# Dividing the attention context by its softmax sums: in each unit, or once for all head groups

## The chip, the cores and the metric

The kernel runs on one core of a Trainium2 chip. The metric is device time in microseconds (us) of one execution; several executions are made and their median is compared. The engines are named as in the profile: PE is TensorE's matmul, PEld its weight load, DVE is VectorE, ACT is ScalarE, POOL is GpSimd, SP is SyncE (which here issues DMAs). L1278 means line 1278 of the kernel before.

## The reference, cut to what matters

The program is a hybrid layer: linear attention, an expert layer, softmax attention, the same expert layer again, each added to x (2 batches of 1024 rows, 128 wide). The part around the change is the softmax attention with 16 heads of width 8:

```python
q = (x @ Wq + bq).reshape(B, S, N_HEADS, D_K).transpose(0, 2, 1, 3)
...
scores = jnp.einsum('bhqd,bhkd->bhqk', q, k) * scale
attn = jax.nn.softmax(scores, axis=-1)
context = jnp.einsum('bhqk,bhkd->bhqd', attn, v)
context = context.transpose(0, 2, 1, 3).reshape(B, S, D)
output = context @ Wo + bo
y = x + output
```

A layer norm of y follows, and then the second expert layer.

## The kernel before, in words

The attention is one block of instructions, `attend` (L1046 to L1307), followed by another, `output` (L1373 on). A block ends only when every engine has reached its end, so the first instruction of `output` waits for the slowest engine of `attend`.

In `attend` the work is cut into 16 units: 4 head groups of 4 heads each, and in each group 4 units (`UNITS`), a unit being 512 queries (`QH`) against the 1024 keys of their batch. A unit has 8 steps over key tiles (`KT`). The generators `schedule` and the lists `opening` and `closing` write out one order of work, and PE, DVE and ACT each walk that same list and do their own part of every item. The first head group is unrolled, the two middle ones are one hardware loop of two iterations, and the last is unrolled again, then `closing`.

The items are:

- "score" (L1320): PE multiplies 128 keys with 512 queries into one of three PSUM banks, and ACT takes the exponential (L1295) into `probs`.
- "max" (L1333): PE makes scores of the unit after, 128 queries by 512 keys, two of them to one pair of banks, and DVE reduces the pair to row maxima (L1264) in `halves`. There are 16 such pairs in a unit. DVE has a ring of two pairs of banks. Before the first matmul of a pair PE waits until the pair before the previous one has been read (`dve_drained`, L1330).
- "values" (L1365): PE adds probabilities times values into one bank. A column of ones beside the values, column 8 of the 9 used of each head, makes the softmax sum.
- "shift" (L1270), and "rows" (L1343, L1300): the row maxima of the next unit are combined, split in three on POOL (L1220 to L1229), turned and loaded by DMA beside the queries.
- "context" (L1305): when a unit's values are all added, ACT copies the bank to `ctxT`. It stands in step 1 of the next unit.
- "turn" (L1351, in step 2 of the next unit): PE transposes `ctxT` in four pieces into one of DVE's two bank pairs. There each query has 4 heads of 32 columns, of which 8 are the context and the ninth is the sum. On DVE it is two instructions: a reciprocal of 4 query tiles x 4 heads = 16 sums (L1276), a wait for it on DVE itself (L1277), and the multiplication of 4 x 4 x 8 = 128 numbers into `ctxb` (L1278), which then counts up `dve_drained` and so frees the bank pair for a max tile.

In the last head group there is no unit after the last, so DVE has no more max tiles from the middle of the unit before the last on. POOL adds two bias rows there (L1254, L1255). `closing` does the last values, the last context and the last turn.

`output` begins with transposes of `ctxb` on PE (L1436), a copy on ACT (L1419), the product with Wo on PE (L1452), and on DVE the addition of the residual and the statistics for the norm (L1383, L1388), four groups of four tiles. Then PE gets 30 matmuls that only keep it busy (L1456, shown at line 82), and the router for the second expert layer follows.

Of the kernel before, what the change touches and what calls it, by code (L numbers as in the profile page):

```python
# [9 lines left out]
ALU = mybir.AluOpType  # L10
AX_X = mybir.AxisListType.X

P = 128
BATCH, SEQ = 2, 1024
NT = BATCH * SEQ // P
# [5 lines left out]
HEADS, DK = 16, 8  # L21
HG = 4
# [9 lines left out]
UNITS = BATCH * SEQ // QH  # L32
KT = SEQ // P
QT = QH // P
# [26 lines left out]
def hybrid_layer(nc, x, a_wq, a_wk, a_wv, a_wo, a_bo, b_wq, b_bq, b_wk, b_bk, b_wv, b_bv, b_wo, b_bo,  # L61
                 b_gamma, b_beta, router_w, router_b, w1, w2, consts, out):
    with ExitStack() as ctx:
        def sb(name, shape, dt=F32):
            return ctx.enter_context(nc.sbuf_tensor(name, shape, dt))

        def sem(name):
            return ctx.enter_context(nc.semaphore(name))

        def own(stack):  # L70

            return lambda name, shape, dt=F32: stack.enter_context(nc.sbuf_tensor(name, shape, dt))
# [783 lines left out]
        def softmax_attention(stack, router):  # L856
            sb = own(stack)
            ctxb = sb("ctxb", [P, NT, P])
# [187 lines left out]
            def attend(sb):  # L1046
# [6 lines left out]
                shift_parts = sb("shift_parts", [P, QT, HG, PARTS], BF16)  # L1053
                shift_rows = sb("shift_rows", [HG * PARTS, 2, QH], BF16)
                ctxT = sb("ctxT", [P, QH])
                rden = sb("b_rden", [P, 2, QT, HG])
                shift_in = [sem(f"shift_in{s}") for s in range(UNITS)]
                v_staged = [sem(f"v_staged{b}") for b in range(BATCH)]
                act_filled, act_drained, dve_filled, dve_drained, values_done = (
                    sem(f"at_{n}") for n in ("af", "ad", "df", "dd", "values"))  # L1060
                shift_ready, shift_link, parts_ready = sem("sh_ready"), sem("sh_link"), sem("sh_parts")
                ctxT_ready, rden_ready, v_clear = (sem(f"cx_{n}") for n in ("T", "rden", "vclear"))
# [5 lines left out]
                ACT_RING, DVE_RING, VALUE_BANK = 3, 2, banks[7]  # L1068
# [5 lines left out]
                def schedule(first, last):  # L1074

                    for s in range(UNITS):
                        for kt in range(KT):
                            ahead = s + 1 if kt < KT // 2 else s + 2  # L1080
                            tile = (kt + KT // 2) % KT * PER_STEP
                            if kt == 1 and (s or not first):
                                yield "context", s - 1, 0, 0
                            for j in range(HG):

                                yield "score", s, kt, j
                                if not (last and ahead >= UNITS):
                                    yield "max", ahead, tile + j // 2, 1 - j % 2
                                if kt == KT // 2 and j == 1 and not (last and s == UNITS - 1):
                                    yield "shift", s + 1, 0, 0  # L1090
                                if j % 2 == 0:
                                    continue
                                if kt:
                                    yield "values", s, kt - 1, j // 2
                                elif s or not first:
                                    yield "values", s - 1, KT - 1, j // 2
                                if kt == 2 and j == 1 and (s or not first):
                                    yield "turn", s - 1, 0, 0
                            if kt == 5 and not (last and s == UNITS - 1):
                                yield "rows", s + 1, 0, 0  # L1100

# [5 lines left out]
                opening += [("shift", 0, 0, 0), ("rows", 0, 0, 0)]  # L1107
                opening += max_tiles(1, 1, MAX_TILES // 2)
                closing = [("values", UNITS - 1, KT - 1, half) for half in range(2)]
                closing += [("context", UNITS - 1, 0, 0), ("turn", UNITS - 1, 0, 0)]  # L1110

                def numbered(work, to_act, to_dve):


                    out, scored = [], {}
                    start = to_act
                    for kind, s, a, j in work:
                        if kind in ("score", "rows"):
                            out.append((kind, s, a, j, to_act))
                            to_act += 1  # L1120
                            if kind == "score":
                                scored[s, a] = to_act
                        elif kind in ("max", "turn"):
                            out.append((kind, s, a, j, to_dve))
                            to_dve += kind == "turn" or j == 0
                        else:
                            out.append((kind, s, a, j, scored.get((s, a), start)))
                    return out, to_act, to_dve

                opening, to_act, to_dve = numbered(opening, 0, 0)  # L1130
                first_group, to_act, to_dve = numbered(schedule(True, False), to_act, to_dve)
                middle_group, act_end, dve_end = numbered(schedule(False, False), to_act, to_dve)
                GROUP_ACT, GROUP_DVE = act_end - to_act, dve_end - to_dve
# [3 lines left out]
                closing, _, _ = numbered(closing, act_end, dve_end)  # L1137

                def in_group(work, i, repeat=1):

                    for kind, s, a, j, place in work:
                        size, ring = ((GROUP_DVE, DVE_RING) if kind in ("max", "turn") else (GROUP_ACT, ACT_RING))
                        slot = place % ring
                        if ring == ACT_RING:
                            bank = banks[slot]
                        else:
                            bank = psum[:, ACT_RING + 2 * slot:ACT_RING + 2 * slot + 2, :]
                        place = repeat * size + (place - size) if ring == DVE_RING else place + (repeat - 1) * size
                        yield kind, i + s // UNITS, s % UNITS, i * UNITS + s, a, j, place, bank

                def rounds(eng, step):

                    for w in in_group(opening, 0):
                        step(*w)
                    for w in in_group(first_group, 0):
                        step(*w)
                    with eng.Fori(1, HGROUPS - 1) as i:
                        for w in in_group(middle_group, i, i):
                            step(*w)
                    for w in in_group(last_group, HGROUPS - 1):  # L1160
                        step(*w)
                    for w in in_group(closing, HGROUPS - 1):
                        step(*w)

                def positive(n):
                    return not isinstance(n, int) or n > 0

                with nc.Block() as block:
# [88 lines left out]
                    @block.vector  # L1257
                    def _(dve):
                        def step(kind, i, s, u, a, j, place, bank):
                            if kind == "max" and j == 0:  # L1260

                                dve.wait_ge(dve_filled, place + 1)
                                qt, pair, half = a // HG, a % HG // 2, a % 2
                                dve.tensor_reduce(halves[:, s % 2, half, qt, 2 * pair:2 * pair + 2],  # L1264
                                                  bank, AX_X, ALU.max, negate=True).then_inc(dve_drained, 1)
                            elif kind == "shift":

                                dve.wait_ge(dve_drained, MAX_TILES - 1 + u * (MAX_TILES + 1) if positive(u)
                                            else MAX_TILES)
                                dve.tensor_tensor(shift[:, s % 2], halves[:, s % 2, 0], halves[:, s % 2, 1], ALU.min  # L1270
                                                  ).then_inc(shift_ready, 1)
                            elif kind == "turn":

                                dve.wait_ge(dve_filled, place + 1)
                                turned = bank[:, 0, :].rearrange("p (q h d) -> p q h d", q=QT, h=HG)
                                dve.reciprocal(rden[:, s % 2], turned[:, :, :, DK]).then_inc(rden_ready, 1)  # L1276
                                dve.wait_ge(rden_ready, u + 1)  # L1277
                                dve.tensor_tensor(ctxb[:, QT * s:QT * (s + 1), bass.ds(i * HG * DK, HG * DK)]  # L1278
                                                  .rearrange("p q (h d) -> p q h d", h=HG),
                                                  turned[:, :, :, 0:DK],  # L1280
                                                  rden[:, s % 2].unsqueeze(3).broadcast_to([P, QT, HG, DK]), ALU.mult
                                                  ).then_inc(dve_drained, 1)

                        rounds(dve, step)

# [175 lines left out]
            with ExitStack() as inner:  # L1461
                attend(own(inner))
# [35 lines left out]
```

## Time and profile before

| what | value |
|---|---|
| three executions | 655.68, 660.28, 661.21 us; median 660.28 |
| the profiled execution | 661.01 us, of which the span from first to last instruction is 659.2 us |
| mean granted TensorE clock in it | 0.901 of full speed |
| busy in the span | PE 84%, DVE 72%, ACT 64%, POOL 19% |
| first and last turn on DVE | 237.5 us and 532.6 us from the span's start |

Times inside the profile are microseconds from the span's start. An instruction's busy time is its own; the idle time noted behind it is that of its engine just before it, with what ended that wait. In the timeline, neighbouring instructions of one kind are merged into one row, and their count stands behind the x.

### The profile page before, as it was taken

Reading aid. Unit: us, or ns where it says so; the run is one execution under the profiler, and the core shown is the slowest. Engines: PE = TensorE matmul, PEld = TensorE weight load, DVE = VectorE, ACT = ScalarE, POOL = GpSimd, SP = SyncE. Lnnn points to the kernel's source line nnn. Section 1 sums busy time; section 2 is a strip of 40 time slices with the busy share of each in tenths; the row PEclk is TensorE's granted clock in tenths of the full one; section 3 lists DMA queues with packets and bytes.
Section 4 is the critical chain, followed back from the end, with each engine's and each line's share of the span. In section 5 each row is a group of like instructions: output and inputs, shape, how many; then the busy total and the mean of one; then the engine's idle time right before and its main releaser. Section 6 shows DMA issues by size and latency. Waiting matters only on the chain. (4 is left out here: it accounts for less than half of the span.)

```text
span 659.2 us, 14421 instructions
## 1 busy us (share of the span) xinstructions
PE 554.1 (84%) x4919; PEld 293.9 (45%) x4920; DVE 472.0 (72%) x872; ACT 424.8 (64%) x764; POOL 125.3 (19%) x184
## 2 busy tenths in 40 slices
PE   3994999928255999999999899999999988499992
PEld 2883799924101222222222222222222255379991
DVE  6876344448598999999999699999995046634443
ACT  2225555505403899999898689889999945466650
POOL 1000566610100000000000000000004103056751
PEclk9995899977755999999999799999999996599997
DMA  6902111121560001000010000100000000211114
GB/s 179 340 2 64 33 46 45 45 80 54 177 219 31 3 13 38 14 23 18 15 37 15 18 23 14 37 14 28 12 3 2 1 2 0 65 33 48 48 45 139
DMA packets 32605, 33.35 MB, mean 51 GB/s; under 512 B 4006, under 2 KB 27366, under 8 KB 32550
## 3 DMA queue, kind: packets, MB, share of 16 engines
q1 hardware_dynamic: 29606, 26.57, 13.0%
q0 software_dynamic: 2944, 6.04, 3.6%
q8 instruction: 37, 0.61, 0.4%
q14 instruction: 18, 0.15, 0.1%
HBM read 19.89 MB, written 12.45 MB: 49 GB/s over the span
## 5 line engine op out<-in xcount | busy, mean ns | idle before, releaser
L1264 DVE TENSOR_REDUCE halves<-psum 128x2 f32<-128x1024 f32 x256 | 295.4, 1219 | 21.5 <-PE psum L1333 20.3
L1295 ACT ACTIVATE probs<-psum 128x512 f32<-128x512 f32 x512 | 274.6, 595 | 38.6 <-PE psum L1320 32.4
L1333 PE MATMUL psum<-kst,qst 48*128 48x512 bf16 x512 | 153.8, 412 | 22.5 <-DVE halves L1264 11.3
L1365 PE MATMUL psum<-probs,vst 128*32 128x256 f32 x2048 | 166.5, 397 | 7.4 <-ACT ctxT L1305 6.0
L1320 PE MATMUL psum<-qst,kst 51*128 51x512 bf16 x512 | 159.2, 391 | 5.2 <-issue 2.8
L792 PE MATMUL psum<-f_xT,f_w_now 128*128 128x128 f32 x736 | 90.1, 276 | 1.7 <-DVE f_xT L706 0.9
L1365 PEld LDWEIGHTS psum<-probs,vst 128*32 128x32 f32 x2048 | 41.0, 108 | 110.2 <-issue 58.7
L792 PEld LDWEIGHTS psum<-f_xT,f_w_now 128*128 128x128 f32 x736 | 85.9, 192 | 2.5 <-DVE f_xT L706 1.3
L1320 PEld LDWEIGHTS psum<-qst,kst 51*128 51x128 bf16 x512 | 34.0, 94 | 108.4 <-ACT probs L1295 89.6
L734 ACT ACTIVATE f_w_now<-w_sb 128x1024 f32 x46 | 48.4, 1056 | 29.1 <-PE psum L792 15.0
L817 POOL DMA_INDIRECT f_xin<-h_rows,f_source x46 | 44.5, 968 | 116.2 <-DVE f_dest L676 89.8
L692 DVE COPY f_xT<-psum 128x128 f32<-128x128 f32 x44 | 12.8, 292 | 68.5 <-PE psum L780 68.5
L1220 POOL TENSOR_TENSOR shift_parts<-shift,once 128x16 bf16<-128x16 f32 x16 | 3.6, 228 | 302.8 <-DVE shift L1270 302.8
L745 ACT ACTIVATE f_up<-psum 128x512 f32<-128x512 f32 x46 | 27.5, 597 | 37.5 <-PE psum L792 37.5
L831 POOL DMA_INDIRECT ys<-f_yout,f_dest x46 | 45.3, 985 | 24.7 <-DVE f_yout L703 24.7
L804 PE MATMUL psum<-w_sb,f_gated 128*128 x368 | 48.8, 276 | 0.1
L1333 PEld LDWEIGHTS psum<-kst,qst 48*128 48x128 bf16 x512 | 31.3, 95 | 38.8 <-DVE halves L1264 26.2
L804 PEld LDWEIGHTS psum<-w_sb,f_gated 128*128 128x128 f32 x368 | 44.7, 192 | 0.4 <-issue 0.4
L82 PE MATMUL psum<-before_bf,ones_bf 128*128 128x512 bf16 x66 | 22.8, 510 | 14.0 <-PEq L612 14.0
L699 DVE TENSOR_TENSOR f_gated<-psum,f_up 128x512 f32<-128x512 f32 x46 | 31.5, 685 | 3.1 <-PE psum L792 3.1
L1300 ACT ACTIVATE shift_rows<-psum 12x512 bf16<-12x512 bf16 x16 | 9.4, 586 | 26.1 <-PE psum L1343 26.1
L1276 DVE RECIPROCAL b_rden<-psum 128x16 f32<-128x16 f32 x16 | 4.0, 250 | 29.0 <-PE psum L1351 29.0
(190 smaller groups left out, 475.2 us busy)
## 6 DMA issues: line engine op xcount, KB each, us to landing
w_sb<-L_ffn_w SPq DMA_DIRECT2D x1, 4096.0 KB, 14.3
qst<-q_parts SPq DMA_DIRECT2D x64, 48.0 KB
kst<-k_parts SPq DMA_DIRECT2D x32, 96.0 KB
h_rows<-H SPq DMA_DIRECT2D x8, 256.0 KB, 2.3
work<-ys SPq DMA_DIRECT2D x8, 256.0 KB, 3.7
q_parts<-parts SPq DMA_DIRECT2D x4, 384.0 KB, 3.1
k_parts<-parts SPq DMA_DIRECT2D x4, 384.0 KB, 3.2
X<-L_attn_a_x SPq DMA_DIRECT2D x2, 512.0 KB, 4.5
```

What stands on the lines that cost most here:

```text
L699: dve.tensor_tensor(gated[:, s, :], banks[2 * s + 1][:], up[:, s, :], ALU.mult).then_inc(gated_ready, 1)
L734: act.activation(w1_now[:, s, :], w1_sb[:, bass.ds(e, 1), :].rearrange("p a n -> p (a n)"), ACT.Copy).then_inc(w1_ready, 1)
L745: act.activation(up[:, s, :], banks[2 * s][:], ACT.Silu).then_inc(up_ready, 1)
L792: last = pe.matmul(banks[2 * s + half][:, j * P:(j + 1) * P], w1_now[:, s, at:at + P], xT[:, s, :], start=True, stop=True)
L804: last = pe.matmul(Y_BANKS[1 - s][:, 0:P], gated[:, 1 - s, j * P:(j + 1) * P], w2_sb[:, bass.ds(e, 1), j, :].rearrange("p a n -> p (a n)") ...
L817: pool.indirect_dma_start(xin[:, n % 2, :], None, h_dram, bass.IndirectOffsetOnAxis(source[:, n:n + 1], 0)).then_inc(xin_ready[n % 2], 16)
L831: pool.indirect_dma_start(ys_dram, bass.IndirectOffsetOnAxis(dest[:, n - 2:n - 1], 0), yout[:, n - 2, :], None).then_inc(y_out, 16)
L1264: dve.tensor_reduce(halves[:, s % 2, half, qt, 2 * pair:2 * pair + 2], bank, AX_X, ALU.max, negate=True).then_inc(dve_drained, 1)
L1295: act.activation(probs[:, a % 4, j, :], bank, ACT.Exp, scale=SCALE).then_inc(act_drained, 1)
L1320: pe.matmul(bank, kst[at:at + ROWS, b, j // 2, a * P:(a + 1) * P], qst[at:at + ROWS, s, j // 2, :], start=True, stop=True).then_inc(act_fi ...
L1333: last = pe.matmul(bank[:, j, :], qst[at:at + PROWS, s, pair, qt * P:(qt + 1) * P], kst[at:at + PROWS, b, pair, half * 512:(half + 1) * 51 ...
L1365: last = pe.matmul(VALUE_BANK[32 * h:32 * (h + 1), cols], vst[:, b, a, h, :], probs[:, a % 4, h, cols], start=(a + j == 0), stop=(a + j == ...
```

## The change: what it does

In each unit the turn on DVE is now one `tensor_copy`: it takes the 9 columns of each head, context and sum, as they are from PSUM into a new SBUF tile `ctxraw` (16 tiles x 16 heads x 9). A new item "norm" does the division for many tiles at once, for all 16 heads: a wait until the copies are written, one reciprocal over the sums, a wait for that on DVE itself, and then one multiplication per four tiles (64 groups of 8 = 512 numbers in a partition). It stands twice: for tiles 0 to 11 in the last unit, right behind the turn of the unit before it, and for tiles 12 to 15 at the very end, behind the last turn. PE, ACT, POOL and SP do what they did.

```diff
-                rden = sb("b_rden", [P, 2, QT, HG])
+                rden = sb("b_rden", [P, NT, HEADS])
+
+                ctxraw = sb("ctxraw", [P, NT, HEADS, DK + 1])
...
                                 if kt == 2 and j == 1 and (s or not first):
                                     yield "turn", s - 1, 0, 0
+                                    if last and s == UNITS - 1:
+                                        yield "norm", 0, 0, UNITS - 1
...
-                closing += [("context", UNITS - 1, 0, 0), ("turn", UNITS - 1, 0, 0)]
+                closing += [("context", UNITS - 1, 0, 0), ("turn", UNITS - 1, 0, 0),
+                            ("norm", 0, UNITS - 1, UNITS)]
...
-                        elif kind in ("max", "turn"):
+                        elif kind in ("max", "turn", "norm"):
                             out.append((kind, s, a, j, to_dve))
-                            to_dve += kind == "turn" or j == 0
+                            to_dve += kind == "turn" or kind == "max" and j == 0
...
                                 turned = bank[:, 0, :].rearrange("p (q h d) -> p q h d", q=QT, h=HG)
-                                dve.reciprocal(rden[:, s % 2], turned[:, :, :, DK]).then_inc(rden_ready, 1)
-                                dve.wait_ge(rden_ready, u + 1)
-                                dve.tensor_tensor(ctxb[:, QT * s:QT * (s + 1), bass.ds(i * HG * DK, HG * DK)]
-                                                  .rearrange("p q (h d) -> p q h d", h=HG),
-                                                  turned[:, :, :, 0:DK],
-                                                  rden[:, s % 2].unsqueeze(3).broadcast_to([P, QT, HG, DK]), ALU.mult
-                                                  ).then_inc(dve_drained, 1)
+                                dve.tensor_copy(ctxraw[:, QT * s:QT * (s + 1), bass.ds(i * HG, HG), :],
+                                                turned[:, :, :, 0:DK + 1]).then_inc(dve_drained, 1)
+                            elif kind == "norm":
+
+                                dve.wait_ge(dve_drained, place)
+                                lo, hi = QT * a, QT * j
+                                dve.reciprocal(rden[:, lo:hi], ctxraw[:, lo:hi, :, DK]).then_inc(rden_ready, 1)
+                                dve.wait_ge(rden_ready, 1 + a // (UNITS - 1))
+                                for t in range(lo, hi, QT):
+                                    dve.tensor_tensor(ctxb[:, t:t + QT, :].rearrange("p q (h d) -> p (q h) d", d=DK),
+                                                      ctxraw[:, t:t + QT, :, 0:DK].rearrange("p q h d -> p (q h) d"),
+                                                      rden[:, t:t + QT, :].rearrange("p q h -> p (q h)").unsqueeze(2)
+                                                      .broadcast_to([P, QT * HEADS, DK]), ALU.mult)
```

## Rows read from the trace of the kernel before

**Rows 1.** Windows of the attention; columns: length, busy us of PE, PEld, DVE, ACT, POOL, clock, DMA

```profile
335.00:355.00 20.00, 19.36 (x204) 5.90 (x203) 19.20 (x20) 18.16 (x35) 1.29 (x5) 1.00 0.10 29
...
515.00:535.00 20.00, 16.89 (x167) 6.14 (x164) 1.10 (x4) 15.34 (x30) 0.00 (x0) 1.00 0.01 2
```

**Rows 2.** Timeline of DVE around a turn in the loop: start, us, instruction [idle before]

```profile
313.58 2.36 DVE L1264 TENSOR_REDUCE halves<-psum 128x2 f32<-128x1024 f32 x2 [0.24 <-PE psum L1333]
315.86 0.25 DVE L1276 RECIPROCAL b_rden<-psum 128x16 f32<-128x16 f32 x1
316.25 0.29 DVE L1278 TENSOR_TENSOR ctxb<-psum,b_rden 128x128 f32 x1
316.67 3.49 DVE L1264 TENSOR_REDUCE halves<-psum 128x2 f32<-128x1024 f32 x3
```

**Rows 3.** Timeline of PE around the same turn

```profile
312.91 0.60 PE L1333 MATMUL psum<-kst,qst 48*128 48x512 bf16 x2
315.12 0.66 PE L1351 MATMUL psum<-tab,ctxT 128*128 128x128 f32 x4
316.00 0.48 PE L1333 MATMUL psum<-kst,qst 48*128 48x512 bf16 x2
317.11 0.60 PE L1333 MATMUL psum<-kst,qst 48*128 48x512 bf16 x2
```

**Rows 4.** Timeline around a turn in the unrolled first group, DVE, then PE

```profile
237.48 0.25 DVE L1276 RECIPROCAL b_rden<-psum 128x16 f32<-128x16 f32 x1
237.76 0.29 DVE L1278 TENSOR_TENSOR ctxb<-psum,b_rden 128x128 f32<-128x128 f32 x1
238.30 3.49 DVE L1264 TENSOR_REDUCE halves<-psum 128x2 f32<-128x1024 f32 x3 [0.24 <-PE psum L1333]
...
237.62 0.39 PE L1333 MATMUL psum<-kst,qst 48*128 48x512 bf16 x2
```

**Rows 5.** Timeline around the turn behind the clock's fall, DVE, then PE

```profile
382.12 0.29 DVE L1278 TENSOR_TENSOR ctxb<-psum,b_rden 128x128 f32 x1 [0.18 <-DVE b_rden L1276]
382.33 3.48 DVE L1264 TENSOR_REDUCE halves<-psum 128x2 f32<-128x1024 f32 x3
...
381.57 0.60 PE L1333 MATMUL psum<-kst,qst 48*128 48x512 bf16 x2
```

**Rows 6.** Timeline of DVE and PE at the end of the attention

```profile
517.97 0.26 DVE L1276 RECIPROCAL b_rden<-psum 128x16 f32<-128x16 f32 x1 [14.42 <-PE psum L1351]
532.57 0.26 DVE L1276 RECIPROCAL b_rden<-psum 128x16 f32<-128x16 f32 x1 [14.02 <-PE psum L1351]
532.86 0.29 DVE L1278 TENSOR_TENSOR ctxb<-psum,b_rden 128x128 f32<-128x128 f32 x1
...
533.48 1.06 PE L1436 MATMUL psum<-tab,ctxb 128*128 128x128 f32 x8 [0.95 <-PEq L1168]
```

**Rows 7.** Groups by line on DVE: prices of like instructions (busy us, mean ns | idle)

```profile
L692 DVE COPY f_xT<-psum 128x128 f32<-128x128 f32 x44 | 12.8, 292 | 68.5 <-PE psum L780 68.5
L431 DVE COPY level<-psum 1x256 f32<-1x256 f32 x1 | 0.4, 412 | 0.9 <-PE psum L547 0.9
L389 DVE RECIPROCAL rden<-rden 128x2 f32<-128x2 f32 x8 | 1.3, 166 | 0.3
L195 DVE RECIPROCAL rstd<-ln_a 128x16 f32<-128x16 f32 x5 | 1.3, 253 | 3.7 <-ACT ln_a L205 3.7
L938 DVE TENSOR_TENSOR rest<-full,parts 128x512 f32<-128x512 f32 x8 | 5.5, 688 | 4.6 <-ACT parts L978 3.6 <-ACT parts L982 1.0
```

**Rows 8.** Windows of the output block (columns as in the first group)

```profile
533.00:536.00 3.00, 2.27 (x18) 2.06 (x19) 0.16 (x2) 1.09 (x2) 0.00 (x0) 1.00 0.03 8
545.00:548.00 3.00, 1.04 (x5) 0.29 (x3) 0.22 (x1) 3.00 (x9) 1.27 (x1) 1.00 0.00 0
557.00:560.00 3.00, 3.00 (x14) 2.25 (x13) 1.11 (x6) 0.33 (x2) 0.00 (x0) 0.50 0.00 0
```

**Rows 9.** Timeline of the output block: PE's transposes at either clock, and DVE's last wait

```profile
535.79 0.60 PE L1436 MATMUL psum<-tab,ctxb 128*128 128x128 f32 x4
558.79 1.06 PE L238 MATMUL psum<-tab,X 128*128 128x128 f32 x4
563.39 0.18 DVE L617 SCALAR_TENSOR_TENSOR shiftn<-mean,rstd 128x16 f32<-128x16 f32 x1 [4.81 <-PEq L1377]
```

More of the change, by code:

```diff
@@ L1141, in in_group @@
                     for kind, s, a, j, place in work:
-                        size, ring = ((GROUP_DVE, DVE_RING) if kind in ("max", "turn") else (GROUP_ACT, ACT_RING))
+                        size, ring = ((GROUP_DVE, DVE_RING) if kind in ("max", "turn", "norm") else (GROUP_ACT, ACT_RING))
                         slot = place % ring
```

## The prediction

> **What bounds the kernel now.** I read the windows first, then the timelines of DVE and PE around single turns, then the end of the attention block. In a window in the middle of the attention PE is busy 19.36 of 20 us, DVE 19.20 and ACT 18.16, at full clock [rows 1]. Three engines are near full, so the share of busy time doesn't say which one sets the pace, and a cut on DVE could be worth everything or nothing. The question has to be asked where the cut is made: what ends the wait of the instruction behind the turn?
>
> In the loop the turn takes DVE from 315.86, the reciprocal, to 316.67, the next max reduction: 0.81 us, of which the two instructions are 0.25 + 0.29 [rows 2]. The reader should set that 316.67 beside PE's row. PE starts the matmuls of that max tile at 316.00, and DVE starts on them 0.67 us later [rows 2, 3]. The same distance stands at a tile for which DVE is known to have waited: matmuls at 312.91, reduction at 313.58, with 0.24 us of idle noted as ended by PE [rows 2, 3]. Again 0.67. In the unrolled group, where the multiplication comes sooner behind the reciprocal, DVE is idle behind the turn for 0.24 us until PE, and the distance is 238.30 - 237.62 = 0.68 [rows 4]. So the reduction behind a turn starts when PE's tile is ready; DVE's turn has ended before, at 316.54 in the loop and at 238.05 in the unrolled group. I looked at the 14 turns that have max tiles behind them: 13 show this. One doesn't, just behind a stretch of low clock: the multiplication ends at 382.41, and the reduction starts 0.76 us behind its matmuls [rows 5].
>
> And why is PE no earlier? Its matmuls at 316.00 wait for the other of DVE's two bank pairs, that is for the reduction ahead of the turn, which ends at 313.58 + 2.36 = 315.94 [rows 2]. The turn's own bank pair is asked for by the next tile only, at 317.11, 0.57 us after the multiplication ended [rows 2, 3]. Nobody waits for the turn. In that stretch PE, its ring of two and the reduction ahead set the pace.
>
> At the end it is different. From the middle of the last unit but one DVE has nothing but turns: it idles 14.42 us before one and 14.02 us before the last [rows 6]. The last turn is on the path: its multiplication ends at 533.15, and PE's first transpose of the next block starts at 533.48, after 0.95 us of waiting for the end of the block [rows 6].
>
> **The change part by part.**
>
> *Sixteen turns become copies.* Removed are a reciprocal of about 0.25 us, a multiplication of 0.29 and the wait between them [rows 2]. Added is a copy of 144 numbers in a partition from PSUM. A copy of 128 costs 292 ns and one of 256 costs 412 [rows 7]; between them, 292 + 16/128 x 120 = 307 ns. The ends are 0.29 and 0.41 us, the second if the steps of 9 and 32 cost something. I take 0.31. In 13 of 14 turns the end of DVE's work moves from 0.68 (loop) or 0.57 us behind its start to 0.31, and the next reduction still waits for PE: gain nothing. What covers a slower copy is the same wait, up to 0.13 us more than today in the loop (316.54 to 316.67). At the odd turn the reduction can come 0.76 - 0.67 = 0.09 us sooner. The sum of all is 0 to -0.1 us; I take 0. PE, which asks for the bank at 317.11, doesn't notice either.
>
> *The first norm, tiles 0 to 11.* It is queued on DVE behind the turn of the last unit but one, at about 518.3. It has one wait for its own copy, a reciprocal of 12 x 16 = 192 and three multiplications of 512. Nothing stands behind it on DVE but the last turn at 532.57 [rows 6]. Reciprocals cost 166 ns for 2 numbers and 253 for 16 [rows 7], so 6.2 ns per further number: 253 + 176 x 6.2 = 1.34 us. A multiplication of 512 is 0.688 us [rows 7], three are 2.06. With the waits about 3.5 us, ending near 521.8, over 10 us before the last turn. It costs nothing. If that cover were gone it would cost those 3.5 us.
>
> *The second norm, tiles 12 to 15.* This is on the path. Before, from the start of the last reciprocal to the end of the multiplication: 533.15 - 532.57 = 0.58 us [rows 6]. After: copy 0.31, wait 0.03 (the gap between the two instructions now: 532.86 - 532.83 [rows 6]), reciprocal of 4 x 16 = 64 sums, wait 0.03, multiplication of 512 numbers 0.69. The reciprocal of 64 isn't in the trace. If it cost what its fixed part costs it would be 0.25; by the slope between 2 and 16 it is 0.253 + 48 x 0.0062 = 0.55 [rows 7]; proportional to its length it would be 1.01. I take 0.55, since the slope is far over the 120 ns / 128 = 0.94 ns per number of the copies [rows 7], so that this operation does pay per number. The sum is 0.31 + 0.03 + 0.55 + 0.03 + 0.69 = 1.61, less 0.58: **+1.0 us**. The bounds are 0.29 + 0.06 + 0.25 + 0.69 - 0.58 = +0.7 and 0.41 + 0.06 + 1.01 + 0.69 - 0.58 = +1.6. All of it passes on, because the block ends with it and PE starts from there.
>
> The Trainium skill speaks of this operation: "VectorE: DVE Perf Modes", section "First, the fixed hardware budget", says that a reciprocal is an iterated division with a repeat count of 8. Read as 8 cycles of 0.96 GHz per number, this would be 8.3 ns against 6.2 by the rows: an estimate of 0.253 + 48 x 0.0083 = 0.65 us, and +1.1 in the sum.
>
> **Against the median.** The profiled execution took 661.01 us, 0.7 above the median of 660.28; in its own terms the forecast is 662.0, and beside the median 661.3.
>
> **The rivals.**
>
> *DVE sets the pace, and its cut counts.* For it: DVE is busy 19.20 of 20 us [rows 1]. If the reduction could follow the copy at once, each of 14 turns would give 0.81 - 0.31 = 0.5 us, 7.0 together; less 1.0 at the end, 660.3 - 6.0 = 654.3. Against it is the 0.67 us distance to PE's matmuls, with and without noted idle [rows 2 to 4]. The same page of the Trainium skill, section "Rules for kernel authors", would side with this rival: chained instructions on VectorE are to be made fewer. The rows agree that the turn gets shorter, but not that the time does.
>
> *The clock falls at the block's end: slower.* PE now idles 0.95 us there [rows 6]; it would idle about 2.0, right behind other waits for the last context. The clock is 1.00 (2.4 GHz) in that window today, and 0.50 (1.2 GHz) later in the block, after the window 545 to 548 in which PE was busy 1.04 of 3 us [rows 8]. If it fell at 534, four transposes would cost 1.06 instead of 0.60 us [rows 9], and I take the same for four products. On the way to the first addition that is 2 x 0.46 = 0.9. Behind it PE would need 2.1 us per group against 0.69 + 4 x 0.2 = 1.5 of DVE: 0.6 for each of three groups, 1.8. Together +2.7: 664.0. Against it: shorter waits do nothing today, and PE works densely on both sides. It decides from the point where the wait is long enough to drop the clock.
>
> *The later fall of the clock goes away.* At 557 to 560 PE runs at half clock [rows 8], and DVE's last wait in the block, 4.81 us, is for PE [rows 9]. If at full clock all of it went but the 0.33 us that a block's end takes (533.15 to 533.48 [rows 6]), that would be 4.5: 661.3 - 4.5 = 656.8. One of the three executions before took 655.68, which is about that much below the others, so this may come and go by itself. A shift of 1 us ahead of it could change how often.
>
> **How the numbers follow.** The forecast, attention unchanged and +1.0 us at the end, has a chance of 0.70; the later fall gone 0.14; the clock falling at the block's end 0.08; DVE setting the pace 0.06; others 0.02. The forecast's own range is 661.0 to 661.9 by the bounds, and some 660 to 663 with the spread of the runs. The range given reaches to the two clock cases: 655.9 to 663.8. About 1% (6.6 us) can be told from no change by a measurement of this kernel. Faster by more needs DVE's whole gain, or the later fall gone on one side only of the comparison: 0.05. Slower by more has no single mechanism that reaches it, but the two kernels could meet different clocks: 0.05. Within 1%: 0.90.
>
> **What would show it right or wrong.** Right: the copy near 0.31 us with an idle wait for PE behind it, the reduction again 0.67 us behind its matmuls, first and last turn still 295.1 us apart, the first norm done by 522, and 1.6 us from the last copy's start to the end of the last multiplication. Wrong: turns closer together (DVE did set the pace), a reciprocal of 64 far from 0.55 us, or a clock below 1.00 at 534 to 540.

## The result and the profile after

The change made the kernel slower: 665.48 us median against 660.16, 11 executions of each, ratio 1.007 with a 95% interval of 1.0047 to 1.0092. That is 3.1 to 6.1 us, where +1.0 was forecast. A second comparison (below, the changed kernel again) gave 663.99 against 659.99, ratio 1.0067 [1.0039, 1.0095].

The profiled execution after took 666.32 us, its span is 664.5, and its mean clock 0.902 against 0.901. The mean hides what happened; it has to be read by place.

First the turn in the loop, in the timeline of DVE and then of PE, the answer to [rows 2] and [rows 3]:

```profile
318.23 0.31 DVE L1281 COPY ctxraw<-psum 128x144 f32 x1
318.97 1.23 DVE L1269 TENSOR_REDUCE halves<-psum 128x2 f32<-128x1024 f32 x1 [0.43 <-PE psum L1344]
...
317.42 0.66 PE L1362 MATMUL psum<-tab,ctxT 128*128 128x128 f32 x4
318.30 0.48 PE L1344 MATMUL psum<-kst,qst 48*128 48x512 bf16 x2
```

The copy takes 0.31 us in place of the 0.68 us that the reciprocal, the wait and the multiplication took. Behind it DVE now idles 0.43 us until PE, and the reduction starts 318.97 - 318.30 = 0.67 us behind PE's matmuls, as before. Before, DVE idled 0.13 us there (316.54 to 316.67). So 0.30 of the 0.37 us that DVE saves show as more idle time; the other 0.07 is the turn, which here starts nearer to PE's matmuls.

Then the end of the attention, the answer to [rows 6], DVE ahead of PE:

```profile
519.65 1.35 DVE L1287 RECIPROCAL b_rden<-ctxraw 128x192 f32<-128x192 f32 x1
521.04 1.90 DVE L1290 TENSOR_TENSOR ctxb<-ctxraw,b_rden 128x512 f32<-128x512 f32 x3
533.91 0.31 DVE L1281 COPY ctxraw<-psum 128x144 f32<-128x144 f32 x1 [10.97 <-PE psum L1362]
534.25 0.55 DVE L1287 RECIPROCAL b_rden<-ctxraw 128x64 f32<-128x64 f32 x1
534.84 0.69 DVE L1290 TENSOR_TENSOR ctxb<-ctxraw,b_rden 128x512 f32<-128x512 f32 x1
539.26 0.69 DVE L1394 TENSOR_TENSOR work<-psum,H 128x512 f32<-128x512 f32 x1 [3.73 <-PE psum L1463]
...
531.43 1.07 PE L1376 MATMUL psum<-probs,vst 128*32 128x256 f32 x16 [0.60 <-ACT probs L1306]
533.21 0.66 PE L1362 MATMUL psum<-tab,ctxT 128*128 128x128 f32 x4 [0.72 <-ACT ctxT L1316]
535.84 1.07 PE L1447 MATMUL psum<-tab,ctxb 128*128 128x128 f32 x8 [1.97 <-PEq L1173]
537.15 2.08 PE L1463 MATMUL psum<-bw_sb,b_hT 128*128 128x128 f32 x8 [0.25 <-ACT b_hT L1430]
539.02 1.06 PE L1447 MATMUL psum<-tab,ctxb 128*128 128x128 f32 x4
541.03 0.60 PE L1447 MATMUL psum<-tab,ctxb 128*128 128x128 f32 x4
```

Rows of the same places in the kernel before, beside [rows 6] and [rows 9]:

```profile
535.99 0.69 DVE L1383 TENSOR_TENSOR work<-psum,H 128x512 f32<-128x512 f32 x1 [2.84 <-PE psum L1452]
...
531.88 0.66 PE L1351 MATMUL psum<-tab,ctxT 128*128 128x128 f32 x4 [0.72 <-ACT ctxT L1305]
534.79 1.16 PE L1452 MATMUL psum<-bw_sb,b_hT 128*128 128x128 f32 x8 [0.25 <-ACT b_hT L1419]
```

The first norm ends at 522.94 and hides in DVE's idle time. The second is on the path: from the copy's start to the end of the multiplication it is 535.53 - 533.91 = 1.62 us, where 0.58 was. PE now waits 1.97 us for the block's end. And then something new. The eight transposes right behind the wait still take 1.07 us, as before. But the first four products with Wo, at 537.15 (eight matmuls in the trace), take 2.08 us in place of 1.16, and four transposes take 1.06 us at 539.02 and 0.60 again at 541.03. PE runs at half speed from about 537 to past 540, and the first addition comes 3.73 us behind DVE's multiplication, not 2.84 (533.15 to 535.99).

The windows say so directly; the sixth column behind the length is the granted clock. In the kernel before it was 1.00 at 533 to 536 [rows 8] and in the two windows behind it, which stand below those of after.

```profile
533.00:536.00 3.00, 0.82 (x6) 0.61 (x7) 1.55 (x3) 0.16 (x1) 0.00 (x0) 1.00 0.00 0
536.00:539.00 3.00, 2.75 (x16) 2.51 (x16) 0.00 (x0) 1.09 (x2) 0.00 (x0) 0.67 0.02 5
539.00:542.00 3.00, 3.00 (x23) 3.00 (x22) 2.30 (x7) 0.93 (x2) 0.00 (x0) 0.76 0.01 3
542.00:545.00 3.00, 3.00 (x21) 2.09 (x20) 2.93 (x11) 1.55 (x2) 0.00 (x0) 1.00 0.01 3
...
580.00:585.00 5.00, 4.09 (x11) 1.27 (x9) 1.88 (x9) 3.00 (x3) 2.25 (x3) 0.50 0.10 26
585.00:590.00 5.00, 4.62 (x25) 4.38 (x26) 0.89 (x2) 1.94 (x3) 1.62 (x2) 0.68 0.09 13
```

```profile
536.00:539.00 3.00, 3.00 (x29) 3.00 (x28) 2.93 (x10) 1.82 (x3) 0.00 (x0) 1.00 0.01 3
539.00:542.00 3.00, 3.00 (x19) 1.56 (x18) 2.93 (x11) 0.66 (x1) 0.00 (x0) 1.00 0.00 0
```

The last two windows of after are the start of the second expert layer. Before, the clock there had already risen. The same two in the kernel before:

```profile
580.00:585.00 5.00, 3.85 (x30) 3.45 (x31) 1.18 (x3) 3.38 (x5) 1.88 (x2) 1.00 0.14 26
585.00:590.00 5.00, 5.00 (x47) 5.00 (x47) 2.36 (x6) 3.11 (x4) 2.92 (x3) 1.00 0.16 43
```

To compare profiles I cut each at the same marks. The columns are: A, first max reduction to first turn; B, first to last turn on DVE; C, last turn's start to the end of DVE's last instruction ahead of the block's end; D, from there to the first addition of the output block; E, to the first instruction of the expert layer on DVE (L617); F, to the experts' first copy of inputs (L706); G, to the end of the span. All in us, from the timelines.

| profile | A | B | C | D | E | F | G |
|---|---|---|---|---|---|---|---|
| before | 55.8 | 295.1 | 0.58 | 2.84 | 27.40 | 17.3 | 78.5 |
| after | 58.4 | 294.1 | 1.62 | 3.73 | 27.86 | 17.5 | 79.9 |

From C on the loss is 1.04 + 0.89 + 0.46 + 0.1 + 1.5 = 4.0 us, of the 5.3 us between the spans. The other 1.3 lie ahead of C in this pair of executions (A +2.5, B -1.0, and the first reduction itself came 0.25 us earlier), which has to be explained by itself.

### The profile page after: what moved, and what is told of

Same layout as the page of the kernel before. It is cut to its first block and busy times, and to the rows that moved or that the text cites. A ratio compares the mean times of both kernels' runs of the same rounds, so it can differ in the third digit from the quotient of the medians.

```text
span 664.5 us, 14409 instructions
## 1 busy us (share of the span) xinstructions
PE 556.6 (84%) x4919; PEld 296.2 (45%) x4920; DVE 473.4 (71%) x862; ACT 424.5 (64%) x764; POOL 125.3 (19%) x184
## 5 line engine op out<-in xcount | busy, mean ns | idle before, releaser
L792 PE MATMUL psum<-f_xT,f_w_now 128*128 128x128 f32 x736 | 91.7, 279 | 1.7 <-DVE f_xT L706 0.9
L792 PEld LDWEIGHTS psum<-f_xT,f_w_now 128*128 128x128 f32 x736 | 87.4, 195 | 2.6 <-DVE f_xT L706 1.4
L1281 DVE COPY ctxraw<-psum 128x144 f32<-128x144 f32 (+1 forms) x16 | 4.9, 304 | 25.4 <-PE psum L1362 25.4
```

The lines of the kernel that those rows point to most:

```text
L792: last = pe.matmul(banks[2 * s + half][:, j * P:(j + 1) * P], w1_now[:, s, at:at + P], xT[:, s, :], start=True, stop=True)
```

## The experiments

Two theories stood against each other. Theory 1: the loss is made at the end of the block, by the longer chain and by the clock, which falls behind PE's longer wait for it. Theory 2: the raw copies in the units cost something too, or disturb the clock in the attention (A and B speak for that at first sight).

**The last unit divided directly.** The other twelve heads of its tiles go with the first norm; the last turn divides its four heads from PSUM as before.

```diff
-closing += [("context", UNITS - 1, 0, 0), ("turn", UNITS - 1, 0, 0),
-            ("norm", 0, UNITS - 1, UNITS)]
+closing += [("context", UNITS - 1, 0, 0), ("turn", UNITS - 1, 1, 0)]
...
+                if a:
+                    t, h = QT * s, i * HG
+                    dve.reciprocal(rden[:, t:t + QT, h:h + HG], turned[:, :, :, DK]).then_inc(rden_ready, 1)
+                    dve.wait_ge(rden_ready, 3)
+                    dve.tensor_tensor(ctxb[:, t:t + QT, h * DK:(h + HG) * DK]
+                                      .rearrange("p q (h d) -> p q h d", h=HG),
+                                      turned[:, :, :, 0:DK],
+                                      rden[:, t:t + QT, h:h + HG].unsqueeze(3)
+                                      .broadcast_to([P, QT, HG, DK]), ALU.mult).then_inc(dve_drained, 1)
+                    return
...
-                dve.wait_ge(rden_ready, 1 + a // (UNITS - 1))
+                h = HEADS - HG
+                dve.reciprocal(rden[:, hi:NT, 0:h], ctxraw[:, hi:NT, 0:h, DK]).then_inc(rden_ready, 1)
+                dve.wait_ge(rden_ready, 2)
+                dve.tensor_tensor(ctxb[:, hi:NT, 0:h * DK].rearrange("p q (h d) -> p q h d", d=DK),
+                                  ctxraw[:, hi:NT, 0:h, 0:DK],
+                                  rden[:, hi:NT, 0:h].unsqueeze(3).broadcast_to([P, QT, h, DK]),
+                                  ALU.mult)
```

> The changed kernel, but the last unit's own four heads are divided straight from PSUM in the last turn as in the kernel before, and the other twelve heads of its tiles are divided with the first norm, in DVE's idle time. The end of the attention is then as long as before (0.58 us from the last reciprocal to the end of the multiplication), and the raw copies in the other 15 units stay. Theory 1, the loss is made at the end of the block (a chain 1.0 us longer, and PE's longer idle time there drops the clock): the time is that of the kernel before, 660.2 us, within 1. Theory 2, the raw copies in the units cost something that the profile does not show, or move PE's clock in the attention: it stays near the changed kernel, less the 1.0 us of the end, 664.4 us.

Measured: 661.37 us against 660.72, ratio 1.0013 [0.9988, 1.0039]. Fifteen of the sixteen turns are raw copies here, and nothing measurable is left of the loss: the interval ends at 663.3 us, below the 664.4 of theory 2. Its end, DVE and PE:

```profile
532.77 0.26 DVE L1282 RECIPROCAL b_rden<-psum 128x16 f32<-128x16 f32 x1 [10.20 <-PE psum L1377]
536.18 0.69 DVE L1409 TENSOR_TENSOR work<-psum,H 128x512 f32<-128x512 f32 x1 [2.83 <-PE psum L1478]
...
533.67 1.06 PE L1462 MATMUL psum<-tab,ctxb 128*128 128x128 f32 x8 [0.95 <-PEq L1172]
```

PE waits 0.95 us and the first addition waits 2.83, both as in the kernel before. The clock is 1.00 from 533 to 548. Theory 2 falls.

**PE kept busy while DVE divides.** The changed kernel, with one line at the end of PE's part of `attend`:

```diff
 rounds(pe, step)
+keep_busy(pe, banks[2], 7)
```

> The changed kernel with 7 more matmuls behind the last turn on PE (7 x 0.21 us, about 1.5 us), written to a bank that nobody reads, so that PE is not idle while DVE divides. Theory 1: the clock stays at 1.00 behind the block's end, the first addition of the output block again starts 2.8 us behind DVE's last multiplication instead of 3.7, and of the 5.3 us only the longer chain is left: 661 to 662.5 us. Theory 2: no effect, 665.5 us.

Measured: 661.38 us against 660.72, ratio 1.0012 [0.9995, 1.0030]. The timeline, DVE ahead of PE:

```profile
532.22 0.69 DVE L1290 TENSOR_TENSOR ctxb<-ctxraw,b_rden 128x512 f32<-128x512 f32 x1
535.73 0.69 DVE L1395 TENSOR_TENSOR work<-psum,H 128x512 f32<-128x512 f32 x1 [2.82 <-PE psum L1464]
...
531.09 1.67 PE L82 MATMUL psum<-before_bf,ones_bf 128*128 128x512 bf16 x7
533.22 1.06 PE L1448 MATMUL psum<-tab,ctxb 128*128 128x128 f32 x8 [0.46 <-PEq L1173]
```

DVE's chain is exactly as long as in the changed kernel, 1.62 us. Only PE's wait is filled, the clock stays at 1.00 from 530 to 548, and the first addition waits 2.82 us again. So the longer chain alone costs about the 1.0 us that was forecast (0.7 us by the medians, -0.3 to +2.0 by the interval), and the rest is the clock.

**The kernel before with a later end.** The reverse: the units stay as they were, and DVE gets work of no use behind its last multiplication, on a tile `spare` of its own: two instructions in one run and four in another, those behind the dots.

```diff
 rounds(dve, step)
+dve.reciprocal(spare[:, 0, 0:64], neg_ones[:, 0:64])
+dve.tensor_tensor(spare[:, 1, 0:400], tab[:, 0:400], tab[:, 0:400], ALU.add)
...
+dve.tensor_tensor(spare[:, 2, 0:400], tab[:, 0:400], tab[:, 0:400], ALU.add)
+dve.tensor_tensor(spare[:, 3, 0:400], tab[:, 0:400], tab[:, 0:400], ALU.add)
```

> The kernel before with two more DVE instructions behind its last multiplication, a reciprocal of 64 and an addition of 400 numbers in a partition on spare tiles, together about 1.1 us, as much as the change adds there. The units are untouched. Theory 1: the whole loss appears, 665 us, with a clock below 1.00 at the start of the output block. Theory 2: only the 1.1 us, 661.3 us.

> The kernel before with four DVE instructions behind its last multiplication, a reciprocal of 64 and three additions of 400 numbers, about 1.9 us more at the end; PE then waits some 2.8 us for the block's end. Theory 1: the clock falls there in nearly every execution, so 1.9 and the clock's 1.4 add to 664 to 665.5 us, and few executions are below 663. If the chain alone counted: 662.6 us.

Measured with two: 663.35 against 660.72, ratio 1.0044 [1.0022, 1.0066]. The chain grew by 0.89 us, the loss is 1.5 to 4.4 and 2.6 by the medians, so a part of it is not the chain. The windows of the output block:

```profile
539.00:542.00 3.00, 2.75 (x16) 2.51 (x15) 0.15 (x1) 1.08 (x2) 0.00 (x0) 0.67 0.03 8
542.00:545.00 3.00, 3.00 (x23) 3.00 (x22) 2.37 (x8) 1.15 (x2) 0.00 (x0) 0.76 0.00 0
```

The clock of 0.67 and 0.76 is that of the changed kernel, in a kernel whose units and division are those of before. PE's wait is 1.82 us here. The medians fall short of the 665 us expected; the executions spread from 660.65 to 669.31, which may mean that the clock does not fall in all of them, but only one was profiled.

Measured with four: 663.05 against 659.99, ratio 1.0050 [1.0027, 1.0074]. Here theory 1 expected 664 to 665.5 us and missed. The clock fell (0.67 and 0.76 in the windows from 533 to 539), but it cost less: the marks give C +1.85, D +1.04, E +0.02, F +0.1, G +0.2, together 3.2, beside 3.1 between the medians. In the changed kernel D, E and G give 2.8. Of the difference 0.3 us lie at the block's end: DVE's end comes later, and the clock was back before the second addition could be held up. The larger part, 1.2 us, lies in the expert layer, whose G is 78.7 here. What a fall costs depends on where the clock is back, and that was no part of my theory.

**Control: PE kept busy in the kernel before**, 4 matmuls at the same place.

> Control: the kernel before with 4 more matmuls behind the last turn on PE (about 0.85 us, inside the 0.95 us that PE waits there now). In the profile of before the clock does not fall at this place, so both theories expect no change: 660.2 us, within 0.6. If it is faster, the clock sometimes falls here in the kernel before too.

Measured: 661.34 against 660.72, ratio 1.0006 [0.9979, 1.0033]. The matmuls help only where there is a fall to prevent. They took 1.03 us, a little more than PE's wait had room for, and the first addition comes 0.2 us later (D 3.05).

**The changed kernel again**, timed once more and then profiled in two single executions; and two more profiles of the changed kernel with PE kept busy.

> The changed kernel unaltered, beside the same runs of the kernel before as the other three, to see how large its loss is on this chip and how its executions spread. Theory 1 (chain 1.0 us longer, clock falling in most executions): 663 to 666 us, ratio 1.004 to 1.009, and executions in two groups, near 661.5 without the fall and 664 or more with it. If only the chain counted: 661.7 us.

> One more profile of the changed kernel, to see how regular its clock is. Theory 1: the clock is below 1.00 for some 5 us behind the block's end (first addition 3.7 us behind the last multiplication), and if that fall also sets when the clock rises in the expert layer, the stretch from the experts' first copy to the end is again 79.9 to 80.2 us, as in the three earlier profiles with the fall and a like delay, and not 78.5. If the two have nothing to do with each other, either value comes.

> As the look before it: 3.7 us to the first addition, and 79.9 to 80.2 us for the experts if the fall sets their clock.

> One more profile of the changed kernel with 7 more matmuls behind the last turn. No fall at the block's end (2.8 us to the first addition); the experts' stretch was 80.2 us in its first profile and may be 78.5 here, as in most profiles without the fall.

> As the look before it: 2.8 us to the first addition; 78.5 or 80 us for the experts.

Measured: 663.99 against 659.99, ratio 1.0067 [1.0039, 1.0095]; the two groups of executions that I expected are not there, the twelve spread evenly from 661.93 to 666.50. The single executions took 664.56 and 664.41, those with PE kept busy 665.19 and 662.85, beside one execution of the kernel before of 661.79. One execution each says little of the time; they were made for their marks. The marks of all profiles with the router as it was (the two with more matmuls there follow):

| profile | A | C | D | E | G | clock falls at the block's end |
|---|---|---|---|---|---|---|
| before | 55.8 | 0.58 | 2.84 | 27.40 | 78.5 | no |
| last unit direct | 55.7 | 0.58 | 2.83 | 27.40 | 78.5 | no |
| before, PE kept busy | 56.6 | 0.58 | 3.05 | 27.40 | 78.7 | no |
| changed, PE kept busy | 56.7 | 1.62 | 2.82 | 27.39 | 80.2 | no |
| the same, second profile | 58.4 | 1.61 | 2.83 | 27.39 | 78.5 | no |
| the same, third profile | 55.6 | 1.62 | 2.82 | 27.39 | 79.0 | no |
| changed | 58.4 | 1.62 | 3.73 | 27.86 | 79.9 | yes |
| changed again | 55.6 | 1.62 | 3.73 | 27.88 | 80.0 | yes |
| changed, third profile | 55.5 | 1.62 | 3.74 | 27.83 | 80.1 | yes |
| changed, fourth profile | 55.8 | 1.62 | 3.73 | 27.96 | 80.1 | yes |
| before, two more on DVE | 58.4 | 1.47 | 3.62 | 28.06 | 80.2 | yes |
| before, four more on DVE | 55.5 | 2.43 | 3.88 | 27.42 | 78.7 | yes |

Three things follow. The fall is regular: it is in all four profiles of the changed kernel, in both with added work on DVE, and in none of the six others. PE's wait for the block's end is 1.82 to 2.78 us where it fell and at most 0.95 where it didn't. Second, column A: 58.4 comes in three profiles, one of them with the units of the kernel before, and 55.5 to 56.7 in all others, so the 2.5 us of the first pair are not the change's. Nor is the 1.0 us of B: it is 292.7 to 294.0 in the four other profiles with the units of before (those with added work on DVE or added matmuls) and 292.9 to 294.1 in the nine with raw copies, so the 295.1 of the first profile is the odd one. The 2.5 us of A are in the clock's first rise in the attention, which is at 0.70 to 0.85 from 220 to 230 in the three profiles and at 1.00 in all others; the windows show it, of after and then of before:

```profile
210.00:220.00 10.00, 9.75 (x56) 1.69 (x55) 7.68 (x8) 6.39 (x12) 0.00 (x0) 0.50 0.01 2
220.00:230.00 10.00, 10.00 (x100) 2.52 (x92) 8.68 (x9) 8.09 (x16) 0.90 (x4) 0.85 0.00 1
```

```profile
210.00:220.00 10.00, 9.75 (x64) 1.85 (x67) 8.57 (x8) 6.91 (x13) 0.00 (x0) 0.63 0.01 2
220.00:230.00 10.00, 10.00 (x112) 2.71 (x104) 10.00 (x11) 9.84 (x20) 0.90 (x4) 1.00 0.01 2
```

Third, column G: all four changed profiles have 79.9 to 80.1. The timeline of PE shows the first sixteen expert matmuls, of after and then of before:

```profile
584.92 3.61 PE L792 MATMUL psum<-f_xT,f_w_now 128*128 128x128 f32 x16 [0.45 <-DVE f_xT L706]
```

```profile
581.06 2.05 PE L792 MATMUL psum<-f_xT,f_w_now 128*128 128x128 f32 x16 [0.45 <-DVE f_xT L706]
```

They take 3.61 us in place of 2.05. That 1.5 us goes with the fall in five of six profiles, but it also came without it, in one of the six others here and in both with more matmuls in the router. So the expert layer's part of the loss is measured, and the 0.7 us left by the medians with PE kept busy speaks for the fall as its cause, but these profiles do not show it.

**More keep-busy matmuls in the router**, alone and with the last unit divided directly.

```diff
-keep_busy(pe, banks[4], 3)
+keep_busy(pe, banks[4], (0, 8, 4, 1)[g])
...
-keep_busy(pe, banks[4], 30)
+keep_busy(pe, banks[4], 41)
```

> The kernel before with more keep-busy matmuls in the router of the output block: 41 in place of 30 ahead of it (11 x 0.21 us, which fills the 2.6 us in which PE waits for the first x), and 8, 4 and 1 in place of 3, 3 and 3 between its groups. It sizes the third rival of the prediction, the fall of the clock there: if the clock stays at 1.00 through the router, up to 4.5 us go, 656 us. If the clock falls all the same, no change, 660.7 us, or a little slower.

> The raw copies in the units with the last unit divided directly, and the same keep-busy matmuls in the router as in the run beside it. If the copies in the units are neutral and the router's clock can be held, it equals the kernel before with the same matmuls, near 656 us; if the copies cost or save something with the clock held, the two differ by more than 1 us.

Measured: 657.75 and 658.09 against 659.99, ratios 0.9949 [0.9928, 0.9971] and 0.9951 [0.9919, 0.9984]. Both beat both kernels, and no difference between them can be measured: the raw copies are neutral here too. But 656 us was expected. In the profile of the first, the window of [rows 8] that had half clock, and DVE's wait of [rows 9]:

```profile
557.00:560.00 3.00, 1.06 (x8) 0.97 (x8) 1.96 (x10) 1.35 (x4) 0.00 (x0) 0.91 0.00 0
560.00:563.00 3.00, 0.78 (x10) 0.79 (x11) 1.95 (x8) 3.00 (x9) 0.00 (x0) 0.50 0.30 90
...
558.72 0.18 DVE L617 SCALAR_TENSOR_TENSOR shiftn<-mean,rstd 128x16 f32<-128x16 f32 x1 [0.80 <-PEq L1377]
```

Column E is 23.02 in place of 27.40 us, 4.38 gone; the wait went from 4.81 to 0.80. But G is 80.0, not 78.5: the clock falls all the same, between 557 and 563 in place of 548 to 551, and the first sixteen expert matmuls, at 576.46, take 3.71 us. A third of the gain is given back there.

## Why the prediction was wrong

Step by step, with what the prediction said of each.

- *What bounds the attention* was right. The reduction behind a turn waits for PE, 0.67 us before and after; the copy freed 0.37 us, 0.30 of which show as more idle time; the direct division of the last unit left 1.0013. The rival in which DVE sets the pace gave 654.3 us and is refuted. One sign asked for did not come: first and last turn are 294.1 us apart, not 295.1. That is not DVE's gain, since kernels with the units of before have 292.7 to 294.0 as well.
- *The prices of the instructions* were right. Copy 0.31 (0.31 expected), reciprocal of 64 0.55 (0.55, and not the 0.65 of the estimate with 8.3 ns per number), of 192 1.35 (1.34), multiplication 0.69, first norm done at 522.9, not by 522, in a profile whose last two turns come 1.3 us later, and far ahead of the turn at 533.9. The second norm's chain is 1.62 us (1.61).
- *"All of it passes on, because the block ends with it and PE starts from there"* is the step that failed. It is true of the 1.0 us, and with PE kept busy that is about all that was lost. But I let the wait end with nothing else changed. PE waits 1.97 us in place of 0.95, and some 1.2 us behind the wait its clock goes from 1.00 (2.4 GHz) to 0.50 (1.2 GHz), so that what follows runs at half speed until past 540.
- That was the second rival, "the clock falls at the block's end", with its time of 664.0 us: 663.99 and 665.48 were measured. I gave it 0.08 because "shorter waits do nothing today" and "PE works densely on both sides". The range, 655.9 to 663.8, was said to reach to both clock cases, but it ends 0.2 us short of this one. PE did not work densely there: between the values' last matmul and the first products with Wo it ran transposes alone, 1.73 us of 4.65 (532.50 to 537.15), and before 1.72 of 3.63 (531.88 - 0.72 = 531.16 to 534.79). The rows had a warning: the later fall in the block comes behind a wait of PE of the same kind (1.04 of 3 us busy, [rows 8]), and I read it as a matter of that place only. The Trainium skill, "TensorE: Matmul & The Clock Gate", Part 1, puts it the other way round from my weighing: "the default state is throttled, and activity releases the throttle." The trace agrees in the fall: a doubled wait, behind two of 0.60 and 0.72 us, went with it in four profiles of four. It doesn't show the release everywhere: at 557 to 560 PE was busy 3.00 of 3 us in the kernel before, and the clock stayed at 0.50 [rows 8].
- Its price was right by luck. To the first addition I had 0.9 us, half from the transposes and half from the products; measured is 0.89, all of it from the products (2.08 - 1.16 = 0.92), because the first transposes still ran at full clock. Behind it I had 1.8, measured 0.46, because the clock is back within some 5 us of the block's end and the additions follow each other as before from the second on. And some 1.5 us were lost in the expert layer, of which I had nothing. Together that is 2.8 where I had 2.7.
- The third rival, the later fall of the clock going away, did not happen in any profile with the router as it was, but its price in the block was nearly right: 4.5 us forecast, 4.38 measured when the router was kept busy. Of the whole time 2.2 us went by the medians, since the expert layer gave some back. The executions of the kernel before near 655 to 656 us were not profiled, and what made them fast stays open.

## What to carry to other kernels

Before you lengthen a chain on one engine, look at what TensorE does meanwhile: the price is the chain, and the clock behind it. Work moved from a covered place to a block's end is paid there in full, even if its sum is small; here 1.0 us of chain cost 4.0 and 5.3 us in two comparisons, of which some 1.5 us in the expert layer are not shown to follow from it. If it must stand there, give TensorE matmuls of no use for as long as it would wait, or leave the last unit's work in its old, short form.

## What the runs showed of the hardware that was not expected

The price of a reciprocal on VectorE, forecast from 2 and 16 numbers, holds up to 192: 0.25 us for 16, 0.55 for 64, 1.35 for 192 in a partition, 6.2 to 6.3 ns per number, beside 0.94 ns for a copied number. What was not expected is the clock. Where it fell at the block's end, D, E and G together are 1.3 to 3.1 us longer than in the kernel before, behind waits of 1.8 to 2.8 us, and the smallest loss, in one profile, stands behind the longest wait.
